# One program for expert tiles and attention, and the output stage's first loads moved into attention

## The diff under test

Phase B is gone. Phase C now runs the 136 expert tiles itself, ahead of unit 0, and works off the ring items of units -3, -2, -1 between the last 36 tiles (`fill`: tile, unit, item). To fit, three PSUM buffers of the expert tiles are single (transposed x, transposed h, output), gate, product and h share one SBUF buffer in place, and attention tensors that are needed later lie where the expert weights lay. SyncE stores the expert tiles instead of GpSimd. The tables of rows and weights are made on VectorE between the tiles (`TABLE_AT`), and the rows of ones of the stacked keys are set by GpSimd. In unit 30, context, x (four groups of 512 rows each) and Wo are loaded; phase D starts with the gates alone.

```diff
-def phase_b(nc, cst, ffn, att, frow_dram, xT_dram, xs, ys, tab):
...
+        TAIL = 36
+        TB = NX - TAIL
+        fill = [(at, -3, ("ring", it)) for at, it in zip((0, 0, 1, 1), PROJ)]
+        fill += [(at, -2, ("ring", it)) for at, it in zip((4, 6), QKT)]
+        fill += [(at, -2, ("ring", it)) for at, it in zip((6, 7, 8, 9), PROJ)]
+        fill += [(8, -2, ("p1", c)) for c in range(2)]
+        fill += [(at, -1, ("ring", it)) for at, it in zip((13, 14), QKT)]
+        fill += sorted([(14 + n * 17 // NMAX, -1, ("ring", it)) for n, it in enumerate(MAXI)]
+                       + [(at, -1, ("ring", it)) for at, it in zip((15, 17, 19, 21), PROJ)]
+                       + [(17, -1, ("p1", c)) for c in range(2)], key=lambda st: st[0])
+        fill += [(32, -1, ("ring", ("mT",)))]
+        fill_sp = [(10, -2, ("stack", 0)), (12, -2, ("stack", 1)), (14, -2, ("stack", 2)),
+                   (19, -1, ("stack", 0)), (21, -1, ("stack", 1)), (23, -1, ("stack", 2)), (35, -1, ("m",))]
...
+        def tiles(eng, body, step, todo):
+
+            for t in range(2 * U):
+                body(t // U, t % U)
+            with eng.Fori(2, TB // U) as i:
+                for j in range(U):
+                    body(i, j)
+            r = {u: 0 for u in range(START, 0)}
+            for k in range(TAIL):
+                body((TB + k) // U, k % U)
+                for at, u, st in todo:
+                    if at != k:
+                        continue
...
+                    step(u, 0, u % NG, st)
...
+                if u == NU - 2:
+                    load_early()
+
+            def load_early():
+
+                sp.wait_ge(st_full, (NU - 2) * NP)
+                sp.wait_ge(cn_stored, 16 * (NU - 3))
+                for n in range(NBUF):
+                    rows = slice(n * TG * P, (n + 1) * TG * P)
+                    for dst, src in ((early["cx"], ctx_dram), (early["xr"], x)):
+                        sp.dma_start(dst[:, n], src[rows, :].rearrange("(t p) d -> p t d", p=P)
+                                     ).then_inc(early["loaded"][n], 16)
+                sp.dma_start(early["wo"][:], cst["wo"]).then_inc(early["wo_loaded"], 16)
...
+            def tile(i, j):
+                load_tile(i, j)
+                store_tile(i * U + j - 5, j - 5)
...
+            def down(t, j, e):
+                pe.wait_ge(fhT_ready, t + 1)
+                if not fixed(t) or t >= 1:
+                    pe.wait_ge(fy_ready, t)
+                for k in range(KD):
+                    ins = M.matmul(y_ps, fhT[:, j % 2, k, :],
...
+            pe.wait_ge(ffn["loaded"], 16 * 2 * E)
+            transpose_x(0, 0)
+            tiles(pe, tile, step, fill)
+            down(NX - 2, (NX - 2) % U, expert(NX - 2))
+            transpose_h(NX - 1, (NX - 1) % U)
+            down(NX - 1, (NX - 1) % U, expert(NX - 1))
             run(body)
...
+            TABLE_AT = 2
+
+            def tile(i, j):
+                t = i * U + j
+                swiglu(t, j)
+                if not fixed(t) or t >= 2:
+                    copy_y(i, j - 2)
+                k = t - TB - TABLE_AT if fixed(t) else -1
+                if k == 0:
+                    row_table()
+                elif 0 < k < E:
+                    row_expert(k)
+                elif k == E:
+                    row_order()
+                elif k == E + 1:
+                    weights_both()
...
@@ phase_d, sync
             def load(i, j):
                 rows = bass.ds((i * NBUF + j) * R, R)
-                for dst, src in ((cx, ctx_dram), (g2, gate_dram), (xr, x)):
+                for dst, src in ((g2, gate_dram), (cx, ctx_dram), (xr, x)):
+                    if dst is not g2 and not later(i, 1):
+                        continue
                     sp.dma_start(dst[:, j], src[rows, :].rearrange("(t p) d -> p t d", p=P)).then_inc(c_loaded[j], 16)
...
-            load(0, 0)
-            sp.dma_start(wo[:], cst["wo"]).then_inc(cst_loaded, 16)
-            for j in range(1, NBUF):
+            for j in range(NBUF):
                 load(0, j)
```

More of the change, by code:

```diff
@@ L721, in phase_c @@
         xT = att["xT"]
-        qst = sb("qst", [P, NG, G, S], BF16)
-        kst = sb("kst", [P, NG, G, S], BF16)
+        wgu, wd = ffn["wgu"], ffn["wd"]
+        fx, fxT, fth, fhT, fy = (ffn[n] for n in ("x", "xT", "th", "hT", "y"))
+        gu_ps = ps[:, 0:2, :]
+        xt_ps, ht_ps, y_ps = (ps[:, 2 + n, 0:D] for n in range(3))
+        placed = {**early["stacks"], **att["late"]}
+        qst = [placed.get(f"qst{j}") or sb(f"qst{j}", [P, G, S], BF16) for j in range(NG)]
+        kst = [placed.get(f"kst{j}") or sb(f"kst{j}", [P, G, S], BF16) for j in range(NG)]
         vst = sb("vst", [P, NG, T, G, 2 * HD])
@@ L784, in phase_c @@
         cn_stored = sem("cn_stored")
-        NW = 4 + 2 * H
+        fx_loaded = [sem(f"fx_loaded{n}") for n in range(U)]
+        fxT_psum = sem("fxT_psum")
+        fxT_ready = sem("fxT_ready")
+        fgu_psum = sem("fgu_psum")
+        fth_ready = sem("fth_ready")
+        fga_ready = sem("fga_ready")
+        fh_ready = sem("fh_ready")
+        fhT_psum = sem("fhT_psum")
+        fhT_ready = sem("fhT_ready")
+        fy_psum = sem("fy_psum")
+        fy_ready = sem("fy_ready")
+        fy_stored = [sem(f"fy_stored{n}") for n in range(U)]
         tab_loaded = sem("tab_loaded")
@@ L893, in plan @@
                 here = [("ring", it) for at, it in todo if at == n]
-                if n == 0 and (not fixed or u >= 1):
+                if n == 0 and u >= 1:
                     ring_here = len(here)
@@ L898, in plan @@
                 out += here
-                if n == P1_AT and any(it in QKT for _, it in todo):
+                if n == P1_AT and u < NU - 2:
                     out += [("p1", 0), ("p1", 1)]
@@ L902, in plan @@
                     out.append(("gate",))
-                out += [("step", *st) for st in OWN[n:n + 1]]
-            return [st[1:] if st[0] == "step" else st for st in out]
-        plans = {u: plan(u) for u in range(START, NU)}
-        def plan_of(u):
-            return plans[u if isinstance(u, int) and u in plans else 1]
-        def ring_of(u):
-            return [st[1] for st in plan_of(u) if st[0] == "ring"]
-        NI = len(ring_of(1))
-        assert NI % NR == 0 and all(len(ring_of(u)) == NI for u in (-1, 0, 1))
@@ L917, in phase_c @@
-        NFILL = sum(len(ring_of(u)) for u in range(START, -1))
+                out += OWN[n:n + 1]
+            return out
+        TAIL = 36
[5 more added lines that the diff above has]
+        fill += [(at, -1, ("ring", it)) for at, it in zip((13, 14), QKT)]
@@ L919, in ring_no @@
+        plans = {u: plan(u) for u in range(NU)}
+        plans.update({u: [st for _, w, st in fill if w == u] for u in range(START, 0)})
+        ring_seq = [(u, st[1]) for u in range(START, NU) for st in plans[u] if st[0] == "ring"]
+        first_no = {u: next((n for n, (w, _) in enumerate(ring_seq) if w == u), len(ring_seq))
+                    for u in range(START, NU)}
+        assert [(u, st[1]) for _, u, st in fill if st[0] == "ring"] == ring_seq[:first_no[0]]
         def ring_no(u, r):
-            if isinstance(u, int) and u < -1:
-                return sum(len(ring_of(w)) for w in range(START, u)) + r
@@ L923, in ring_no @@
-            short = NI - len(ring_of(NU - 3)) if isinstance(u, int) and u == NU - 2 else 0
-            return u * NI + (NI + NFILL - short + r)
+            return first_no[u] + r
         def bank_no(u, r):
-            return ring_no(u if isinstance(u, int) else 1, r) % NR
+            return (first_no[u] + r) % NR
         def run(body):
-            for u in range(START, NU):
+            for u in range(NU):
                 body(u, u // NG, u % NG)
@@ L936, in steps @@
             r = 0
-            for st in plan_of(u):
+            for st in plans[u]:
                 if st[0] == "ring":
@@ L976, in store, with body @@
                              .rearrange("(t p) d -> p t d", p=P), cn[:]).then_inc(cn_stored, 16)
+            def body(u, i, j):
+                if u >= 1:
+                    store(u - 1, (j - 1) % NG, i if j else i - 1)
+                if u < NU - 2:
+                    for n in range(3):
+                        load_stack(u + 2, (j + 2) % NG, n)
+                if u < NU - 1:
+                    load_m(u + 1, (j + 1) % NG)
+                if j == 0 and i < B - 1:
+                    load_x(i + 1)
+                store_gate(u)
+                if u == NU - 2:
+                    load_early()
@@ new lines, in _, with load_tables @@
+            skewed = (frow_dram.rearrange("n p r -> n (p r)")[:, P - 1:P - 1 + P * (NREL - 1)]
+                      .rearrange("n (p r) -> n p r", p=P))
+            assert TB // U - 1 >= H
+            def load_tables(h):
+                sp.dma_start(bias[:, bass.ds(h, 1), :].rearrange("p o r -> p (o r)"),
+                             skewed[bass.ds(2 * h, 1), :, 0:WB].rearrange("o p r -> (o p) r")
```

(233 more changed lines are left out.)

399 lines of the change are left out of this document (74 added, 325 removed).

## The program it belongs to

```python
x = L0_attn_x                                   # (8, 1024, 256), f32
xn = _layernorm(x)
s = attention(xn)          # 16 heads of 16, rotary, bias by distance, causal softmax, @ Wo
g = silu(moe(xn))          # 8 experts of 256, top 2 of them by the router, combined by renormalised weights
out = x + s * g
```

## Where the time went without the edit

| | before |
|---|---|
| median of three runs | 2089.55 us |
| profiled execution, and its span | 2090.67 us, 2089.0 us |
| busy: TensorE / VectorE / ScalarE / GpSimd | 1754.7 / 1513.2 / 1058.0 / 952.5 us |
| mean DMA rate | 105 GB/s |
| HBM read / written | 95.70 / 76.69 MB |

### One profiled run, no edit

One profiled execution on the slowest core, in us unless ns is written; L12 is line 12 of the kernel. 1 busy time (PEld: TensorE's weight loads), 2 busy tenths in 40 slices (PEclk: granted clock), 3 DMA queues, 4 the chain that ended last, 5 costly groups with the idle time before them and its releaser, 6 DMA issues. The chain is left out here.

```text
span 2089.0 us, 36526 instructions
## 1 busy us (share of the span) xinstructions
PE 1754.7 (84%) x10133; PEld 933.1 (45%) x10134; DVE 1513.2 (72%) x4710; ACT 1058.0 (51%) x2307; POOL 952.5 (46%) x1018
## 2 busy tenths in 40 slices
PE   4452699999996898899899899899889989988767
PEld 3341366666664344444444444444434444432255
DVE  6564233333336888989989999999888998999445
ACT  1110233333332366666666676676666667666522
POOL 3777211111114356556556656656555555563200
PEclk7555899999998799999999999999999999999889
DMA  5775333322223353353444344344345344443099
GB/s 192 263 271 188 135 110 105 105 95 85 85 86 52 52 92 52 72 98 57 72 89 65 67 90 69 65 91 70 60 84 76 57 93 72 62 72 52 26 330 324
DMA packets 178649, 218.48 MB, mean 105 GB/s; under 512 B 60567, under 2 KB 136602, under 8 KB 176460
## 3 DMA queue, kind: packets, MB, share of 16 engines
q1 hardware_dynamic: 159308, 164.84, 36.7%
q0 software_dynamic: 19200, 51.93, 7.1%
HBM read 95.70 MB, written 76.69 MB: 83 GB/s over the span
## 5 line engine op out<-in xcount | busy, mean ns | idle before, releaser
L1269 ACT ACTIVATE c_prob<-c_ps 128x512 f32<-128x512 f32 (+2 forms) x1248 | 646.9, 567 | 253.2 <-DVE c_ps L1208 228.6
L1071 PE MATMUL c_ps<-c_qst,c_kst 99*128 99x512 bf16 (+3 forms) x1536 | 438.4, 337 | 42.2 <-ACT c_prob L1269 28.2
L1208 DVE TENSOR_TENSOR c_ps<-c_ps,att_bias 128x240 f32<-128x240 f32 (+2 forms) x896 | 380.4, 438 | 114.8 <-PE c_ps L1071 103.3
L1052 PE MATMUL c_ps<-c_kst,c_qst 96*128 96x512 bf16 (+3 forms) x1536 | 416.2, 338 | 20.9 <-DVE c_mp L1178 15.9
L1178 DVE CUSTOM_DVE_ANT_1 c_ps<-c_ps,att_biasT 128x512 f32<-128x512 f32 x600 | 408.5, 707 | 18.7 <-PE c_ps L1052 16.0
L1082 PE MATMUL c_ps<-c_prob,c_vst 128*32 128x512 f32 (+3 forms) x3072 | 329.3, 501 | 45.5 <-ACT c_prob L1269 43.7
L1071 PEld LDWEIGHTS c_ps<-c_qst,c_kst 99*128 99x128 bf16 x1536 | 134.6, 98 | 403.7 <-ACT c_prob L1269 225.1
L589 PE MATMUL b_ps<-ffn_wgu,b_xT 128*128 x544 | 258.0, 597 | 0.7 <-ACT b_xT L637 0.4
L673 DVE SCALAR_TENSOR_TENSOR b_ga<-b_th,b_ps 128x256 f32<-128x256 f32 x136 | 57.3, 421 | 275.4 <-ACT b_th L644 275.4
L562 POOL DMA_DIRECT2D tiles_y<-b_y x136 | 73.5, 540 | 349.1 <-DVE b_y L686 348.7
L1183 DVE TENSOR_REDUCE c_mp<-c_ps 128x1 f32<-128x384 f32 (+3 forms) x352 | 217.0, 633 | 0.0
(11 more groups left out here) (142 smaller groups left out, 2223.3 us busy)
## 6 DMA issues: line engine op xcount, KB each, us to landing
c_qst<-c_part SPq DMA_DIRECT2D x192, 128.0 KB, 4.8
c_kst<-c_part SPq DMA_DIRECT2D x192, 128.0 KB, 5.8
b_xt<-queue_x SPq DMA_DIRECT2D x136, 128.0 KB, 2.0
tiles_y<-b_y POOLq DMA_DIRECT2D x136, 128.0 KB, 2.2
a_xb<-in_x SPq DMA_DIRECT2D x8, 1024.0 KB, 6.2
xT<-a_xT SPq DMA_DIRECT2D x8, 1024.0 KB, 12.1
att_xT<-xT SPq DMA_DIRECT2D x8, 1024.0 KB, 5.6
gate<-c_z SPq DMA_DIRECT2D x32, 256.0 KB, 2.4
```

The source lines that it names most:

```text
L1052: ins = M.matmul(bank[:, c:c + keys], qst[0:KROWS, j % NG, h, qt * P:(qt + 1) * P], kst[0:KROWS, j % NG, h, k0:k0 + keys], start=True, sto ...
L1071: ins = M.matmul(st_ps[q % NS][:, at:at + e - c], kst[0:KROWS + MROWS, j, h, kt * P:(kt + 1) * P], qst[0:KROWS + MROWS, j, h, kt * P + c:k ...
L1208: V.tensor_tensor(near, near, bias[:, j * G + h:j * G + h + per, 0:w], ALU.add).then_inc(biased, 1)
L1269: nc.scalar.activation(prob[:, at:at + per, c:e], st_ps[q % NS][:, 0:per * (e - c)].rearrange("p (h k) -> p h k", h=per), ACT.Exp).then_in ...
```

## Timing with the edit

The kernel now needs 1.2% less time.

The kernel after takes 2062.7 us (median of four runs, 2056.92 to 2066.38) against 2086.8 us for the kernel before on the same chip: ratio 0.9877, 95% interval 0.9855 to 0.9898, about 26 us faster. 2045 us was forecast, with 2031 as the low end and 2060 as the high one. The direction was right, the size was not: the time lies above the high end.

What follows compares the result with a forecast made beforehand. TensorE was taken to bound the expert stage and DMA the output stage, with a seam of waits after the experts. 2089.5 - 35 (seam) - 9 (output stage) = 2045.5 us; predicted 2045 us, range 2031 to 2060.

Steps and rivals of the forecast that it cites:

- the seam: Between expert tiles and first attention score: 73 us go, 34 of TensorE work and 4 of allowance return, -35 us.
- the output stage: Last stage, bound by DMA: moving 4.46 MB of loads earlier saves 13 us at most, forecast as -9 us.
- the pitch of the expert tiles: Expert loop: 3.01 us a tile should stay, as single buffers for transposes and outputs are copied within the tile.
- the way to lose: Last 36 tiles: inserted items' in-order waits lower the clock for half the tail, 71 us more, 2117 us; chance slower 0.03.
- The 4 us of idle queue: Start of the output stage: only gates are loaded, then the queue idles some 4 us until a first group is done.

## Looking back

### Why the prediction missed the size

**Main cause.** The kernel became faster because the chained start of attention was spread between the last 36 expert tiles. With these items put behind the last tile again, and everything else of the change kept, it took 2097.08 us in place of 2062.7; the kernel before took 2090.4 in the same set of runs. It became less fast than forecast because SyncE, which now also stores the expert tiles, loads the next ones too late. With each tile's store moved one tile back in SyncE's order the kernel took 2044.6 us; 2045 was forecast. The 18.1 us between the two kernels is the whole miss: by the traces 12.6 us of it lie in the loop ahead of the inserted items and 6.0 among them. That 2044.6 falls so near to 2045 is in part luck, as the seam then gave 3.4 us more than forecast and the output stage about 2 us less.

**The step that failed** is that the pitch of the expert tiles (the time from one to the next) should stay, because the single PSUM buffers are copied within the tile. The buffers were indeed harmless: with them in place and only the store moved, TensorE was busy all of 300 to 400 us. What was not followed was the engine that took over the stores. The kernel before loaded a tile as soon as an input buffer was free. In the kernel after, each load stands behind a store that waits for a copy on VectorE, and once in four tiles, in 16 turns of the loop, behind two loads of bias tables as well. In the turn looked at, that load went out 2.2 us ahead of its tile's transposes and took 2.0 to 2.1 us to land. In these 16 turns four tiles took 12.97 us on the mean and not 12.04. The loads of tables alone are not to blame: the kernel before issues them on SyncE too, and the kernel with the later store has them without a stall. From the first tile to the first inserted item the kernel took 324.87 us, and 312.32 with the later store: 12.6 us. With nothing but the stores on SyncE put into the kernel before, TensorE did the same 372 matmuls in 100 us, where that kernel does 399, and its expert stage took 14.4 us longer.

**The second part of the same loss** lies among the last 36 tiles: 144.96 us from the first inserted item to the first score, and 138.95 with the later store. Two tiles came late there, behind a store and six loads of stacked queries and keys in SyncE's order, and cost 1.6 and 4.4 us. The second held TensorE for 1.65 us, and the gate and up after it ran at about half speed (3.63 us, 1.88 normally), so mostly at the lower of the clock's two levels; the granted clock of 620 to 640 us is 0.91 there and 1.00 with the later store. That waits would pull the clock down was named as the way to lose, there by waits of the inserted items and at a far larger size than this.

**The seam**, the stretch between expert tiles and first score, was forecast to give 35 us. Without the late loads it gives 38.4 (first score at 676.57 us, 714.94 before), so this sum was right within 4 us. With them it gives 20.6.

**The output stage** was forecast to give 9 us. It gave 6.4 in the traces (106.4 to 100.0 us), and with its early loads put back into it, alone, the stage took 106.6 us again. The term was a little too large: TensorE still waited 9.24 us for the first gates, where it had waited 12.74 for everything. The 4 us of idle queue that the forecast took off had no row behind them, and no run here measures them.

**The landing time.** The 128 KB loads of tiles that SyncE issued in the loop landed 2.0 to 2.1 us after their issue, so one that goes out 2.2 us ahead of its transposes leaves 0.1 to 0.2 us. The Trainium skill, "DMA: Bandwidth & Descriptors", section "Anatomy of one DMA", gives a transfer about 2.0 us of fixed cost that does not shrink with its size, for the path issued by GpSimd. By the fit that it gives for that path a 128 KB load would take an estimated 2.3 us; the loads here, on another path, are a little below it.

### What to carry to other kernels

When a transfer is moved to another engine, look at what stands behind it in that engine's order: a store that waits for a result delays every load after it, even when DMA itself is a third busy. Count each load's lead against its landing time at the busiest turn of the loop, not at the mean one, and count it up to where the engine's instruction stream reaches the wait, which here was 1.4 us ahead of where the tile was used. A chain of dependent preparations is worth spreading over a stage in which the engine that would wait has other work, as its waits are then filled. Here that was worth some 33 us, though the stage was bound by TensorE itself and TensorE's own time for the chain stayed.

### What was not expected of the hardware

A tile that came only just in time cost more than it was late. In the kernel after, TensorE waited hardly at all before such a tile's transposes, and then 0.80 us before loading the weights of gate and up, which the profile puts down to "issue". The releaser that it names for the matmul, the copy of the transposed tile, cannot be the cause by the program: this gate and up needs the copy of one tile earlier. Between the transposes and gate and up TensorE's program reads the number of the next expert from SBUF, and the trace has that read (L1018) and the register instruction that carries the wait for the tile (L984; L982 is the one ahead of it). A stalled tile, whose transposes start at 315.15 us and gate and up at 316.12; the last line is the read of the next tile, whose transposes start at 319.02:

```profile
L982 PEldq FUSED_REGOPS  x1: 46/46/46, 313.6 to 313.6; - x1
...
L984 PEldq ALU_OP  x1: 32/32/32, 315.0 to 315.0; - x1
...
L1018 PEldq TENSOR_LOAD <-tile_table x1: 298/298/298, 315.3 to 315.3; - x1
...
L1018 PEldq TENSOR_LOAD <-tile_table x1: 308/308/308, 318.1 to 318.1; - x1
```

TensorE's instruction stream stood at the wait from 313.6 to 315.0 us, while the matrix unit still had work until the tile landed, and so came to the read only at 315.3, behind the transposes; in the next tile it reads 0.9 us ahead of them. From the read to the weights of gate and up 0.84 us pass. From 255 to 540 us the read comes behind the transposes in 16 of 89 tiles, the 16 stalls, with 0.84 to 0.85 us each, and in no tile of the kernel before or of the one with the later store. So the stall is this read and the register instructions behind it, no longer done ahead; a kernel that reads before it waits for the tile was not tried. The Trainium skill, "DMA: Bandwidth & Descriptors", section "Latency and other measured facts", gives a `tensor_load` a floor of about 600 ns; the rows of the read here last 0.30 us, which is less, and the 0.84 us include the register instructions behind it.

Attention units took 39.3 us mostly, but some took about 40.8 (by the times of the context stores): eight in the trace before, three in the trace after. Five units at some 1.5 us are about the 6.9 us by which attention differs between the two traces, and may be part of the spread of 6 to 10 us in the times of either kernel. In the kernel with the later store seven such units showed and attention took as long as before, so they do not belong to the change; their cause is open.
